# Splitting the last scale of a graph network's layer norm between GpSimd and ScalarE

## The chip, the cores and the metric

The kernel runs on one core of a Trainium2 chip. The metric is the device time of one execution in microseconds (us), the median of several runs. The engines of the core are TensorE (PE: matmuls; PEld: its weight loads), VectorE (DVE), ScalarE (ACT), GpSimd (POOL) and SyncE (SP, which issues DMAs). A q behind an engine's name means its sequencer, which waits and issues DMAs.

## The reference

There are 8 batches of 1024 nodes with 64 channels, and one 1024 x 1024 adjacency matrix that all batches share. Each batch is an attention over the nodes, mixed by the adjacency matrix, with a residual and a layer norm over the 64 channels:

```python
Q = x @ Wq.T + bq ; K = x @ Wk.T + bk ; V = x @ Wv.T
score = softmax(Q @ K.T, axis=1)
out = (score @ adj) @ V
y = x + out
result = (y - mean(y)) / sqrt(var(y) + 1e-5)        # over the 64 channels
```

Everything is float32.

## The kernel before

The 1024 nodes of a batch are 8 chunks of 128 nodes, which lie on the 128 partitions. A tile such as `y` is 128 x 8 x 64: eight chunks of 64 channels. The product of the adjacency matrix with the inputs of all batches (`ax`) is made once, early. Then the batches run as a pipeline: TensorE makes a batch's scores, chunk by chunk, VectorE takes their maxima and ScalarE their exponentials (`probs`, with sums), `ax` divided by those sums is `ax_scaled`, TensorE adds up `ax_scaled` times `probs` over the chunks (`aggregate`), ScalarE copies the sum out (`agg`), and TensorE multiplies it by the V weights (`mix`). VectorE adds the residual and makes mean and variance by batch-norm instructions (`stats`, `moments`), GpSimd centers and scales (`center`, `normalize`), and SyncE stores the batch.

Each engine runs its own list of instructions in the order in which they are written, and semaphores (`wait_ge`, `then_inc`) are the only order between engines. Nothing is planned at run time.

The last batch (number 7) has nothing behind it to hide its layer norm, so its nodes are cut into two parts (`LAST_PARTS`): part 0 has three of four column groups, which are 6 chunks, and part 1 has the fourth, 2 chunks. Each part is aggregated, copied, mixed and normalized by itself:

- TensorE: `aggregate_last` and `mix_last` for part 0, then for part 1.
- VectorE: `last_sums` (line 736 the residual, line 741 the statistics) and `last_moments_of` (line 748) for part 0, then for part 1; `last_reciprocals` (line 754) for part 0; centering of part 1 (line 765); `last_reciprocals` for part 1; scaling of part 1 (line 770).
- ScalarE: `copy_last` (line 583) for both parts, `root_last` (line 588) for both, each a square root of variance plus epsilon into `last_deviation`; then the store of part 0 on its own DMA queue (line 605), which waits for `last_normalized[0]`. Line 578 is a dummy square root, far ahead, and line 594 the square root of the batch before.
- GpSimd: centering of part 0 (line 873) when its moments are there, then scaling of part 0 by `last_rstd` (line 877), six chunks in one instruction, which sets `last_normalized[0]`.
- SyncE: the store of part 1 (line 311), which waits for `last_normalized[1]` from line 770, and then the wait for all stores, with which the kernel ends.

Of the kernel before, what the change touches and what calls it, by code (L numbers as in the profile page):

```python
# [8 lines left out]
ACT = mybir.ActivationFunctionType  # L9
# [3 lines left out]
B, N, C = 8, 1024, 64  # L13
P = 128
# [22 lines left out]
LATER_ADJ = ((3, 0, 24), (4, 0, 12), (4, 12, 24), (5, 0, 14), (5, 14, 24), (6, 0, 12), (6, 12, 24), (7, 0, 24))  # L37

LAST_PARTS = (range(0, 3), range(3, 4))

# [11 lines left out]
def gnn_resnorm_kernel(nc: bass.Bass, xT, xn, x_rows, adj_early, adjT, w_all, out):  # L54

    ctx = ExitStack()
    with ctx:
        def sb(name, shape, dt=F32):
            return ctx.enter_context(nc.sbuf_tensor(name, shape, dt))
# [4 lines left out]
        def sem(name):  # L64
            return ctx.enter_context(nc.semaphore(name))
# [37 lines left out]
        last_rstd = sb("last_rstd", [P, NCH])  # L103
# [29 lines left out]
        y = sb("y", [P, NCH, C])  # L133
# [69 lines left out]
        last_rstd_done = sem("last_rstd_done")  # L203
        last_centered = sem("last_centered")
        end_centered = sem("end_centered")
        last_normalized = [sem(f"last_normalized{i}") for i in range(2)]

        BURSTS = len(AGG_BURSTS)
# [13 lines left out]
        def chunks_of(part):  # L222

            return slice(HALVES * part[0], HALVES * (part[-1] + 1))

        def columns(part):
            return slice(part[0] * P, (part[-1] + 1) * P)
# [10 lines left out]
        def _(sp):  # L238
# [69 lines left out]

            part = LAST_PARTS[1]
            sp.wait_ge(last_normalized[1], 1)  # L310
            sp.dma_start(out[LAST][:, columns(part)], y[:, chunks_of(part), :]).then_inc(out_stored, 16)
            sp.wait_ge(out_stored, 16 * (LAST + len(LAST_PARTS)))

        @block.tensor
        def _(pe):
# [122 lines left out]
            def aggregate_last(i, chunks):  # L438

                part = LAST_PARTS[i]  # L440
                for j in chunks:
# [8 lines left out]
            def mix_last(i):  # L450
                pe.wait_ge(last_copied, i + 1)
                mix(LAST_PARTS[i], scores[0][:, i, :]).then_inc(last_mixed, 1)

            def mix(ks, into):


                for n, k in enumerate(ks):
                    for t in range(2):
                        at = k * P + t * C
                        last = nc.tensor.matmul(into[t * C:(t + 1) * C, n * P:(n + 1) * P],  # L460
                                                agg[:, at:at + C], wv_blocks, start=True, stop=True)
                return last
# [39 lines left out]
        def _(act):  # L502
# [56 lines left out]
            for b in range(HEAD):  # L559
                for i in range(BURSTS):  # L560

                    if group < NCH and (group - ADJ_BUFS, 24) in [(g, end) for g, _, end in LATER_ADJ[:b * BURSTS + i]]:
                        round_adj(group)
                        group += 1
                    exps(b, i)
# [14 lines left out]
            def copy_last(i):  # L580
                at = columns(LAST_PARTS[i])
                act.wait_ge(last_aggregated, i + 1)
                nc.scalar.activation(agg[:, at], last_into[i][:, 0:at.stop - at.start], ACT.Copy).then_inc(last_copied, 1)

            def root_last(i):
                at = chunks_of(LAST_PARTS[i])
                act.wait_ge(last_moments, i + 1)
                nc.scalar.activation(last_deviation[:, at], moments[:, at, 1], ACT.Sqrt,
                                     bias=eps_tile[:, 0:1]).then_inc(last_rooted, 1)
# [11 lines left out]
            root_last(0)  # L601
            root_last(1)
            part = LAST_PARTS[0]
            act.wait_ge(last_normalized[0], 1)
            act.dma_start(out[LAST][:, columns(part)], y[:, chunks_of(part), :]).then_inc(out_stored, 16)

        @block.vector
        def _(dve):
# [85 lines left out]
            for b in range(HEAD):  # L694
                for i in range(BURSTS):
                    maxima(b, i)
                    if i == 0:
                        split_next_qk(b)
                    if b == 1 and i == 0:
                        reciprocals(0)  # L700
                    if b * BURSTS + i < len(LATER_ADJ):
                        group, _, end = LATER_ADJ[b * BURSTS + i]
                        if end == 24:
                            copy_ax(group)
# [69 lines left out]
        def _(pool):  # L774
# [83 lines left out]
            for b in range(LAST):  # L858
# [4 lines left out]
                if b > 0:  # L863
# [6 lines left out]
            at = chunks_of(LAST_PARTS[0])  # L870
            span = [P, at.stop - at.start, C]
# [2 lines left out]
                                    ALU.subtract).then_inc(last_centered, 1)  # L874
            pool.wait_ge(last_rstd_done, 1)
            pool.wait_ge(last_centered, 1)
            nc.gpsimd.tensor_tensor(y[:, at, :], y[:, at, :], last_rstd[:, at].unsqueeze(2).broadcast_to(span),
                                    ALU.mult).then_inc(last_normalized[0], 1)

# [35 lines left out]
```

## Time and profile before

| | before |
|---|---|
| median of 3 runs | 176.13 us (175.98 to 176.79) |
| the profiled execution | 175.69 us |
| its span, first to last instruction | 173.9 us |
| PE busy | 166.7 us (96%) |
| PEld busy | 104.4 us (60%) |
| DVE busy | 127.4 us (73%) |
| ACT busy | 104.8 us (60%) |
| POOL busy | 72.1 us (41%) |
| granted TensorE clock, mean | 0.996 |

The times of instructions below are us from the start of the span. The busy shares are over the whole span; the change lies in its last four microseconds, so the views that matter are those of a stretch: the timeline (which lists instructions in order of time), the chain of waits (the work that ended last, followed back), and the groups of instructions by line and shape. The profiled execution is the one all rows come from; it is a little under the median of the three runs.

### The profile page before, as it was taken

The numbers are of one execution on the slowest core, as the hardware profiler recorded it, in microseconds if no ns is written. First come the engines' busy times: TensorE is split into PE (matmuls) and PEld (weight loads), VectorE is DVE, ScalarE is ACT, GpSimd is POOL, SyncE is SP. The second block draws the span as 40 slices with busy tenths as digits, with TensorE's granted clock in tenths as the row PEclk, the third lists the DMA queues.
The fourth block names the chain that finished last, engine by engine and source line by source line (L and its number), as shares of the span: only waits on it lengthen the run. The fifth ranks groups of instructions, "written<-read, shape, count | busy, mean of one in ns | idle before, by whom it ended". The sixth has DMA issues, their size and how long they took to land.

```text
span 173.9 us, 3112 instructions
## 1 busy us (share of the span) xinstructions
PE 166.7 (96%) x1176; PEld 104.4 (60%) x1176; DVE 127.4 (73%) x256; ACT 104.8 (60%) x180; POOL 72.1 (41%) x66
## 2 busy tenths in 40 slices
PE   7899999999999999999999999999999999999970
PEld 7687878888788788445454554454563544343550
DVE  0569357788798893788879969987996899244553
ACT  4567507487788753776955867786586587002220
POOL 0699990442705420040140644180073045918143
PEclk9999999999999999999999999999999999999998
DMA  5999790600160051307006034303601101221111
GB/s 139 339 391 404 193 302 28 169 4 0 39 144 4 0 126 34 147 0 181 0 36 149 0 99 124 82 2 100 147 0 60 60 4 62 60 78 43 64 62 60
DMA packets 9343, 17.11 MB, mean 98 GB/s; under 512 B 1264, under 2 KB 2672, under 8 KB 9328
## 3 DMA queue, kind: packets, MB, share of 16 engines
q1 hardware_dynamic: 9184, 16.72, 31.9%
q8 instruction: 9, 0.15, 0.3%
q10 hardware_dynamic: 144, 0.20, 0.3%
q14 instruction: 6, 0.05, 0.1%
HBM read 10.62 MB, written 2.10 MB: 73 GB/s over the span
## 4 chain that ended last, share of the span: by engine, by line
PE 92%; DMA 3%; DVE 2%; SPq 1%; ACT 1%; issue 0%; DVEq 0%
PE acc L433 29%; PE scores L364 28%; PE acc L418 16%; PE acc L377 6%; PE acc L460 4%; PE scores L326 3%; PE acc L444 3%; PE scores L377 3%; DMA x_nodes<-xn 3%; DVE stats L741 1%; PE scores L444 1%; SPq L249 0%; DVE y L736 0%; DVE moments L748 0%; PE scores L460 0%
## 5 line engine op out<-in xcount | busy, mean ns | idle before, releaser
L536 ACT ACTIVATE probs<-scores,neg_max 128x1024 f32<-128x1024 f32 x64 | 71.4, 1116 | 38.7 <-DVE neg_max L638 38.7
L638 DVE TENSOR_REDUCE neg_max<-scores 128x1 f32<-128x1024 f32 x64 | 75.0, 1216 | 11.2 <-PE scores L364 11.2
L433 PE MATMUL acc<-probs,ax_scaled 128*64 128x512 f32 x224 | 51.5, 597 | 0.0
L433 PEld LDWEIGHTS acc<-probs,ax_scaled 128*64 128x64 f32 x224 | 14.9, 136 | 26.2 <-issue 25.9
L811 POOL TENSOR_TENSOR ax_scaled<-ax,recip 128x512 f32<-128x512 f32 (+2 forms) x8 | 7.5, 937 | 47.4 <-DVE recip L655 38.1
L364 PE MATMUL scores<-qk_high 64*128 64x512 f32 x64 | 27.0, 422 | 0.0
L364 PE MATMUL scores<-qk_high,k_high 64*128 64x512 f32 x64 | 27.0, 422 | 0.0
L364 PE MATMUL scores<-qk_high,k_low 64*128 64x512 f32 x64 | 24.9, 389 | 0.0
L364 PE MATMUL scores<-qk_high,qk_low 64*128 64x512 f32 x64 | 24.9, 389 | 0.0
L364 PE MATMUL scores<-qk_low,qk_high 64*128 64x512 f32 x64 | 24.9, 389 | 0.0
L364 PE MATMUL scores<-qk_low,k_high 64*128 64x512 f32 x64 | 24.9, 388 | 0.0
L783 POOL TENSOR_TENSOR adj_low<-adj_raw,adj_high 128x1024 fp32r<-128x1024 f32 x5 | 12.0, 2396 | 18.2 <-ACT adj_high L516 18.2
L364 PEld LDWEIGHTS scores<-qk_high,k_high 64*128 64x128 f32 x64 | 11.7, 183 | 10.5 <-issue 8.5
L418 PE MATMUL acc<-xn_high,adj_high 64*128 64x512 f32 x80 | 15.8, 387 | 0.0
L418 PE MATMUL acc<-xn_low,adj_high 64*128 64x512 f32 x80 | 15.8, 387 | 0.0
L364 PEld LDWEIGHTS scores<-qk_high 64*128 64x128 f32 x64 | 11.7, 184 | 6.0 <-issue 2.4
L624 DVE SCALAR_TENSOR_TENSOR qk_low<-scores,weights,qk_high 128x512 fp32r<-128x512 f32 x16 | 11.3, 747 | 3.0 <-ACT qk_high L523 2.9
L364 PEld LDWEIGHTS scores<-qk_high,k_low 64*128 64x128 f32 x64 | 11.8, 184 | 1.4
L364 PEld LDWEIGHTS scores<-qk_high,qk_low 64*128 64x128 f32 x64 | 11.8, 184 | 1.2
L536 ACT ACTIVATION_READ_ACCUMULATOR probs<-scores,neg_max 128x1 f32 x64 | 12.5, 195 | 0.0
L364 PEld LDWEIGHTS scores<-qk_low,qk_high 64*128 64x128 f32 x64 | 11.8, 185 | 0.9
L364 PEld LDWEIGHTS scores<-qk_low,k_high 64*128 64x128 f32 x64 | 11.8, 185 | 0.5
(80 smaller groups left out, 251.0 us busy)
## 6 DMA issues: line engine op xcount, KB each, us to landing
adj_raw<-adjT SPq DMA_DIRECT2D x5, 512.0 KB, 6.6
x_nodes<-xn SPq DMA_DIRECT2D x8, 256.0 KB, 5.3
x_half<-xT SPq DMA_DIRECT2D x8, 256.0 KB, 3.2
k_high<-qk_high SPq DMA_DIRECT2D x16, 128.0 KB, 2.3
k_low<-qk_low SPq DMA_DIRECT2D x16, 128.0 KB, 2.3
x_own<-x_rows SPq DMA_DIRECT2D x8, 256.0 KB, 2.6
out<-normed SPq DMA_DIRECT2D x7, 256.0 KB, 2.0
early_raw<-adj_early SPq DMA_DIRECT2D x8, 192.0 KB, 5.1
```

The lines of the kernel that those rows point to most:

```text
L326: last = nc.tensor.matmul(projection(batch)[:, h, :], left[rows(h), :], right[rows(h), :], start=(n == 0), stop=(n == len(products) - 1))
L364: last = nc.tensor.matmul(buffer_of(j)[:, h, :], keys(own, other, par, h, j), queries[rows(h), par, h, :], start=(n == 0), stop=(n == len( ...
L377: return nc.tensor.matmul(early_into[group], early(left, group, k), right[:, k, :], start=start, stop=stop)
L418: last = nc.tensor.matmul(acc[:, h, :], left[rows(h), k * P:(k + 1) * P], right[rows(h), k, :], start=(at == 0), stop=(at == len(products) ...
L433: last = nc.tensor.matmul(acc[rows(h), b % 2, :], ax_scaled[:, b % 2, j, :], probs[:, b % HEAD, j, h * BANK:(h + 1) * BANK], start=(j == 0 ...
L444: last = nc.tensor.matmul(last_into[i][rows(h), 0:len(part) * P], ax_scaled[:, LAST % 2, j, :], probs[:, LAST % HEAD, j, at:at + len(part) ...
L460: last = nc.tensor.matmul(into[t * C:(t + 1) * C, n * P:(n + 1) * P], agg[:, at:at + C], wv_blocks, start=True, stop=True)
L536: nc.scalar.activation(probs[:, par, j, :], buffer_of(j)[:, :, :].rearrange("p h m -> p (h m)"), ACT.Exp, bias=neg_max[:, par, j:j + 1], a ...
L624: nc.vector.scalar_tensor_tensor(out=qk_low[:, batch % 2, h, :], in0=projection(batch)[:, h, :], scalar=bias[:, h:h + 1], in1=bits(qk_high ...
L638: nc.vector.tensor_reduce(neg_max[:, batch % HEAD, j:j + 1], buffer_of(j)[:, :, :].rearrange("p h m -> p (h m)"), AX_X, ALU.max, negate=Tr ...
L783: nc.gpsimd.tensor_tensor(adj_low[:, n % ADJ_BUFS, :], adj_raw[:, n, :], bits(adj_high[:, n % ADJ_BUFS, :]), ALU.subtract).then_inc(adj_sp ...
L811: last = nc.gpsimd.tensor_tensor(ax_scaled[:, b % 2, at, :], ax[:, at, b * C:(b + 1) * C], recip[:, b % 2, at].unsqueeze(2).broadcast_to([ ...
```

## The change

In part 0 of the last batch GpSimd's scaling instruction covers chunks 0 to 2 in place of 0 to 5. ScalarE scales chunks 3 to 5, one activation (Copy, with `last_rstd` of the chunk as the scale of each partition) for each chunk, behind its two square roots and in front of the store of part 0. ScalarE waits for the centering by GpSimd and for the reciprocal by VectorE ahead of these; the last of them sets a new semaphore `last_scaled`, and the store waits for it and, as before, for GpSimd's `last_normalized[0]`.

```diff
+POOL_SCALES = slice(0, 3)
+ACT_SCALES = range(3, 6)
...
+        last_scaled = sem("last_scaled")
...
             root_last(0)
             root_last(1)
             part = LAST_PARTS[0]
+            act.wait_ge(last_centered, 1)
+            act.wait_ge(last_rstd_done, 1)
+            for k in ACT_SCALES:
+                last = nc.scalar.activation(y[:, k, :], y[:, k, :], ACT.Copy, scale=last_rstd[:, k:k + 1])
+            last.then_inc(last_scaled, 1)
+            act.wait_ge(last_scaled, 1)
             act.wait_ge(last_normalized[0], 1)
             act.dma_start(out[LAST][:, columns(part)], y[:, chunks_of(part), :]).then_inc(out_stored, 16)
...
             pool.wait_ge(last_rstd_done, 1)
             pool.wait_ge(last_centered, 1)
+
+            at = POOL_SCALES
+            span = [P, at.stop - at.start, C]
             nc.gpsimd.tensor_tensor(y[:, at, :], y[:, at, :], last_rstd[:, at].unsqueeze(2).broadcast_to(span),
                                     ALU.mult).then_inc(last_normalized[0], 1)
```

## Rows read from the trace of the kernel before

**Rows 1.** The page's chain that ended last, share of the span by engine.
```profile
PE 92%; DMA 3%; DVE 2%; SPq 1%; ACT 1%; issue 0%; DVEq 0%
```

**Rows 2.** The chain of waits, 165 to 174 us: start, us, what.
```profile
170.46 0.18 DVE last_rstd L754
...
170.66 0.62 DVE y L770
```

**Rows 3.** Timeline of the tail: start, us, engine, line, operation, tiles, shapes [idle before].
```profile
168.07 0.28 ACT L583 ACTIVATE agg<-scores 128x128 f32<-128x128 f32 x1 [1.85 <-PE scores L444]
...
169.33 0.83 POOL L873 TENSOR_TENSOR y<-y,moments 128x384 f32<-128x384 f32 x1 [2.07 <-DVE moments L748]
169.35 0.30 ACT L588 ACTIVATE last_deviation<-moments,eps_tile 128x6 f32<-128x6 f32 x1 [1.00 <-DVE moments L748]
...
170.01 0.16 DVE L754 RECIPROCAL last_rstd<-last_deviation 128x6 f32<-128x6 f32 x1
170.13 0.30 ACT L588 ACTIVATE last_deviation<-moments,eps_tile 128x2 f32<-128x2 f32 x1 [0.49 <-DVE moments L748]
170.13 0.29 DVE L765 TENSOR_TENSOR y<-y,moments 128x128 f32<-128x128 f32 x1
170.31 0.83 POOL L877 TENSOR_TENSOR y<-y,last_rstd 128x384 f32<-128x384 f32 x1
...
170.66 0.62 DVE L770 TENSOR_TENSOR y<-y,last_rstd 128x128 f32<-128x128 f32 x1
171.17 0.40 ACTq L605 DMA_DIRECT2D out<-y  x1
171.31 0.33 SPq L311 DMA_DIRECT2D out<-y  x1
```

**Rows 4.** Timeline, around 157 us, GpSimd and VectorE.
```profile
157.08 1.05 POOL L820 TENSOR_TENSOR cent<-y,moments 128x512 f32<-128x512 f32 x1 [4.29 <-DVE moments L674]
157.12 1.56 DVE L723 TENSOR_TENSOR ax_scaled<-ax,recip 128x512 f32<-128x512 f32 x1
```

**Rows 5.** SyncE's own waits, 150 to 175 us: total us, times, longest.
```profile
SPq L57 <- DMA out<-y: 1.8, 1, 1.8
```

**Rows 6.** DMA issues by line: KB each, median us to landing.
```profile
out<-y ACTq DMA_DIRECT2D x1, 192.0 KB, 2.0
out<-y SPq DMA_DIRECT2D x1, 64.0 KB, 2.2
```

**Rows 7.** GpSimd's groups by shape: busy us, mean ns | idle before.
```profile
L811 POOL TENSOR_TENSOR ax_scaled<-ax,recip 128x448 f32<-128x448 f32 x1 | 0.9, 937 | 3.0 <-DVE ax L633 3.0
...
L811 POOL TENSOR_TENSOR ax_scaled<-ax,recip 128x64 f32<-128x64 f32 x1 | 0.3, 292 | 6.3 <-DVE ax L633 6.3
```

**Rows 8.** ScalarE's groups by shape: busy us, mean ns | idle before.
```profile
L523 ACT ACTIVATE qk_high<-scores,weights 128x512 fp32r<-128x512 f32 x16 | 10.1, 684 | 1.0 <-PE scores L326 1.0
...
L573 ACT ACTIVATE agg<-acc 128x512 f32<-128x512 f32 x7 | 4.1, 592 | 11.6 <-PE acc L433 11.6
...
L578 ACT ACT_TABLE_LOAD x1 | 1.3, 1283 | 0.0
L583 ACT ACTIVATE agg<-acc 128x384 f32<-128x384 f32 x1 | 0.5, 491 | 0.4 <-PE acc L444 0.4
...
L583 ACT ACTIVATE agg<-scores 128x128 f32<-128x128 f32 x1 | 0.3, 277 | 1.9 <-PE scores L444 1.9
```

**Rows 9.** Timeline of ScalarE, two activations of line 523 in a row.
```profile
27.82 1.26 ACT L523 ACTIVATE qk_high<-scores,weights 128x512 fp32r<-128x512 f32 x2
```

**Rows 10.** Stretches behind 171.2 us: busy by engine, PEclk, DMA share, GB/s.
```profile
171.20:173.90 2.70, 0.00 (x0) 0.00 (x0) 0.08 (x1) 0.00 (x0) 0.00 (x0) 0.76 0.29 97
...
171.90:172.10 0.20, 0.00 (x0) 0.00 (x0) 0.00 (x0) 0.00 (x0) 0.00 (x0) 1.00 0.12 46
...
172.70:172.90 0.20, 0.00 (x0) 0.00 (x0) 0.00 (x0) 0.00 (x0) 0.00 (x0) 0.50 0.81 223
172.90:173.10 0.20, 0.00 (x0) 0.00 (x0) 0.00 (x0) 0.00 (x0) 0.00 (x0) 0.50 0.04 10
```

## The prediction

> **What bounds the kernel now.** I read the page's own chain of waits first. Of the span, 92% is TensorE [rows 1], and the change touches no instruction of TensorE, so all of it concerns the few microseconds behind TensorE's last matmul. The closer view of the same chain [rows 2] ends in VectorE (behind ScalarE's second root a reciprocal at 170.46, and then the scale of line 770 from 170.66 to 171.28), and not in GpSimd, whose scale is the thing that is split.
>
> The timeline of the tail [rows 3] shows why the two still belong together. GpSimd's scale (line 877) runs from 170.31 to 170.31 + 0.83 = 171.14, and ScalarE issues the store of the first part at 171.17. VectorE's scale of the second part (line 770) starts at 170.66 and needs 0.62, to 171.28; SyncE issues the second store at 171.31. The same shape of operation with the same kind of broadcast operand, line 765, took 0.29, most of it while GpSimd did nothing. So 0.33 of line 770 is not its own work: it ends 171.28 - 171.14 = 0.14 behind GpSimd. The same pair stands at 157 us [rows 4]: GpSimd's line 820 runs to 157.08 + 1.05 = 158.13, and VectorE's line 723, a multiply of 512 columns, begins at 157.12 and takes 1.56, to 158.68, which is 0.55 behind GpSimd, four times the 0.14 for four times the columns. I read it so: a VectorE tensor_tensor with both operands in SBUF moves nothing while GpSimd's tensor_tensor runs, and then takes about 0.14 per 128 columns.
>
> SyncE then waits 1.8 us for the last store [rows 5]; the stores land 2.0 us (192 KB, ScalarE's) and 2.2 us (64 KB, SyncE's) after their issue [rows 6]. The span ends at 173.9, the profiled execution at 175.69, 1.8 outside the span.
>
> **The change part by part.** Everything up to 170.31 stays: the three ScalarE scales stand behind both roots in ScalarE's order, so neither reciprocal of VectorE moves.
>
> GpSimd removes three of six chunks. The nearest rows are 64 columns at 0.292 and 448 at 0.937 [rows 7], and 384 at 0.828 [rows 3]: from 64 to 384 that is 0.536 / 320 = 1.675 ns a column. For 192 columns: 0.292 + 128 x 0.001675 = 0.506. It ends at 170.31 + 0.51 = 170.82, 0.32 sooner. Nothing is queued behind it.
>
> VectorE's line 770 then ends at the later of 170.82 + 0.14 = 170.96 and 170.66 + 0.29 = 170.95, so at 170.96, and SyncE issues 0.03 later, at 170.99 instead of 171.31: **0.32 sooner**. The floor of 0.29 is reached at the same point, so a still shorter GpSimd scale would give nothing more here.
>
> ScalarE adds three activations of 128x64 with a scale per partition. No row has one, so bounds. Line 583 took 0.491 for 384 columns and 0.277 for 128 [rows 8], 0.836 ns a column, so 64 columns are 0.277 - 64 x 0.000836 = 0.223 from PSUM and with no operand per partition. Line 523, which has a bias per partition, took 0.684 where line 573 of equal width took 0.592 [rows 8]: 0.092 more. I take 0.223 + 0.092 = 0.32 each. Two of line 523 in a row need 1.26 together [rows 9], not 1.37: the next starts 0.11 before the last has ended. So the first scale can start at 170.43 - 0.11 = 170.32, each next one 0.21 later, and the third ends at 170.32 + 2 x 0.21 + 0.32 = 171.06. Both its inputs are there by then: the reciprocal ends at 170.17 and the centering at 169.33 + 0.83 = 170.16 [rows 3].
>
> No table load comes with them: the Copy of line 583 at 168.07 is followed by the Sqrt of line 588 at 169.35 [rows 3], and the only load of the tail is the 1.283 of line 578 [rows 8], ahead of both, so Copy and Sqrt live on one table.
>
> Then ScalarE has a wait on its own semaphore, and the old wait on GpSimd, done at 170.82. Only its store is queued behind these. The store followed GpSimd's end by 0.03 (171.17 - 171.14); GpSimd itself needed 0.15 from the end of line 873 to the start of line 877 with two waits between [rows 3]. I take 0.1 for the pair. The first store is issued at 171.16, between 170.85 (activations of 0.22 that step by 0.11, so that GpSimd's end decides) and 171.53 (0.32 each and no overlap: 170.43 + 0.96 + 0.14). Before it was 171.17: **no change**.
>
> The stores meet on the same 16 DMA engines. They are busy for 0.29 x 2.7 = 0.78 us in all between 171.2 and the end, nearly idle until 172.1 (0.12 in the last 0.2 us), still at 0.81 from 172.7 to 172.9, and done soon after 172.9 (0.04 in the next 0.2 us) [rows 10]. Today ScalarE's 192 KB come first and SyncE's 64 KB queue behind them. If SyncE issues 0.17 ahead of ScalarE, its quarter of the work (0.2 us) fills engines that stand idle now, and the end is set by ScalarE's 192 KB: 171.16 + 0.9 to its first data (now 172.1 - 171.17) + 0.58 (three quarters of 0.78) = 172.64, plus what is left over of SyncE's 0.2, so 172.64 to 172.84 against some 172.95 now. That is a gain of 0.1 to 0.3; I take **0.2**, since the two issues are close and the engines share.
>
> Sum: 175.69 - 0.2 = 175.49 for a profiled execution. The median of the three runs shown is 176.13, 0.44 above that execution, and the runs spread over 175.98 to 176.79; I carry the 0.2 to the median: 176.13 - 0.2 = **175.9**. Ends from the unknown costs: 0.32 sooner at best (ScalarE at its lower bound, both stores 0.32 earlier: 175.8), 0.3 later at worst short of a table load (the second rival: 176.4).
>
> **The rivals.**
> First, a shift of the end is swallowed by the DMA engines: the first store, unmoved at 171.17, carries three quarters of the bytes, and the engines begin when its data do. For it: they are at 0.8 or more until 172.9 [rows 10], so the second store's earlier issue buys only a new order. Against it: they are idle before 172.1, when the second store's data could now come. Time: 176.1.
>
> Second, the other side: ScalarE becomes the end. If the activations don't overlap, the third ends at 170.43 + 3 x 0.32 = 171.39, and behind two waits the first store goes at 171.53, 0.36 later than now. It would land 2.0 later, at 173.53 [rows 6], against 171.31 + 2.2 = 173.51 now, so even; with 0.1 more in each of the three, for an operand per partition whose price no row shows at this width, it is 0.3 later. It decides as soon as the three take over about 1.0 us together. Against it is the overlap of rows 9; for it, that no row shows three short ones in a row. Time: 176.1 to 176.4, so 176.3.
> The Trainium skill ("ScalarE: Activation LUTs", Rules for kernel authors) speaks for this rival: it budgets about 0.3 us for every activation and 0.83 ns an element. By that estimate the three are 3 x 0.353 = 1.06 us, the store would go at about 171.6, and the time would be 176.3. The trace agrees on the slope (0.836) and on the long copies, but its rows run into each other by 0.11.
>
> Third, the scale per partition costs a reload of ScalarE's function table: 1.283 [rows 8], and the store goes 1.3 later: 177.4. The Copy between the load for Sqrt and the Sqrts speaks against it.
>
> Fourth, the change doesn't free VectorE: line 770 is slow for a reason of its own. The second store stays at 171.31 and the end with it: 176.1. Against it stand the 0.29 of line 765 and the pair at 157 us; I put it with the first rival.
>
> **How the numbers follow.** What a measurement can tell here from no change is about 0.5%, 0.88 us; the forecast, both unchanged cases and the ScalarE case all lie inside. Forecast (175.9) 0.55; unchanged (first and fourth rival, 176.1) 0.22; ScalarE late (176.3) 0.17; table load (177.4) 0.03; the remaining 0.03 for a median that falls by over 0.5% for a reason that no row shows. So faster 0.03, same 0.93, slower 0.04 (the table load, and a little of a very slow ScalarE). The range has the best end (175.8) and ScalarE's worst (176.4), each widened by about 0.35, half of the 0.8 by which the three runs lie apart and a little less: 175.4 to 176.7.
>
> **What would show it.** In the timeline of the changed kernel: GpSimd's scale at 0.50 to 0.52; line 770's successor at 0.29 to 0.31 and ending 0.14 behind GpSimd; three activations of about 0.32 each that start 0.2 apart; SyncE's store issued at about 170.99, ahead of ScalarE's at about 171.16; the last landing 0.1 to 0.3 sooner. Wrong would be a table load in the tail, a store of ScalarE after 171.4, or a VectorE scale still at 0.5 or more with GpSimd's already over.

## The result

| | before | after |
|---|---|---|
| median of 22 runs each | 175.52 us (175.25 to 176.79) | 175.16 us (174.52 to 176.07) |
| the profiled execution | 175.69 us | 175.37 us |
| its span | 173.9 us | 173.5 us |
| start of GpSimd's last scale to the end of the span | 3.56 us | 3.17 us |

The ratio of after to before is 0.9974 (95% interval 0.9963 to 0.9986), which is 0.46 us with 0.25 to 0.65 about it. The kernel is faster, by less than the 0.5% that the prediction called no change. Each ratio below is to the kernel before, run beside it; the ratios leave out one execution of 192.28 us in e1 and one of 430.53 us in e8, which were in a slow state. The last line of the table is called T below. It is the better measure for hundredths of a microsecond: GpSimd's last scale starts anywhere from 169.94 to 171.06 in the traces of this study (e5 aside), although no edit touches what lies ahead of it, and T leaves that out. The two traces of the kernel before (3.56 and 3.58) and the two of the changed kernel (3.17 and 3.18) agree within 0.02.

The tail in the timeline of after (columns as in [rows 3]; line 877 is now 890, 770 is 780, 605 is 615, 311 is 315):

```profile
170.20 0.29 DVE L775 TENSOR_TENSOR y<-y,moments 128x128 f32<-128x128 f32 x1
170.20 0.30 ACT L592 ACTIVATE last_deviation<-moments,eps_tile 128x2 f32<-128x2 f32 x1 [0.49 <-DVE moments L758]
170.38 0.51 POOL L890 TENSOR_TENSOR y<-y,last_rstd 128x192 f32<-128x192 f32 x1
170.40 0.81 ACT L611 ACTIVATE y<-y,last_rstd 128x64 f32<-128x64 f32 x3
170.53 0.17 DVE L764 RECIPROCAL last_rstd<-last_deviation 128x2 f32<-128x2 f32 x1
170.73 0.30 DVE L780 TENSOR_TENSOR y<-y,last_rstd 128x128 f32<-128x128 f32 x1
171.06 0.33 SPq L315 DMA_DIRECT2D out<-y  x1
171.24 0.37 ACTq L615 DMA_DIRECT2D out<-y  x1
```

Everything stands 0.07 later than before from the start, so read it from the start of GpSimd's scale. That took 0.83 and takes 0.51. VectorE's scale took 0.62 and takes 0.30. SyncE's store went 1.00 after that start and goes 0.68 after it; ScalarE's went at 0.86 and goes at 0.87. The order of the two stores has turned round.

ScalarE's group of three, by shape (busy us, mean ns):

```profile
L611 ACT ACTIVATE y<-y,last_rstd 128x64 f32<-128x64 f32 x3 | 0.8, 333 | 0.0
```

Three of 0.333 in 0.81: each starts 0.24 behind the one before. No table load stands among them. The chain of waits of after ends in ScalarE where it ended in VectorE [rows 2]:

```profile
170.20 0.09 ACT last_deviation L592
170.29 0.12 issue
170.40 0.81 ACT y L611 x3
```

The DMA issues of after, KB each and us to landing, against [rows 6]:

```profile
out<-y ACTq DMA_DIRECT2D x1, 192.0 KB, 1.9
out<-y SPq DMA_DIRECT2D x1, 64.0 KB, 1.6
```

Both land sooner behind their issue than before (2.0 and 2.2). The stretches of after (DMA share is the last number but one), against [rows 10]:

```profile
171.90:172.10 0.20, 0.00 (x0) 0.00 (x0) 0.00 (x0) 0.00 (x0) 0.00 (x0) 1.00 0.85 243
...
172.50:172.70 0.20, 0.00 (x0) 0.00 (x0) 0.00 (x0) 0.00 (x0) 0.00 (x0) 1.00 0.88 323
172.70:172.90 0.20, 0.00 (x0) 0.00 (x0) 0.00 (x0) 0.00 (x0) 0.00 (x0) 1.00 0.07 16
```

The 16 DMA engines stood at 0.12 from 171.9 to 172.1 and at 0.81 from 172.7 to 172.9; now these are 0.85 and 0.07. Counted from the start of GpSimd's scale, the work has moved to the front by about a quarter of a microsecond.

### The profile page after: what moved, and what is told of

Read it like the earlier page. It is cut to its first block, busy times and chain, and to the rows that moved or that the text cites. A ratio compares the mean times of both kernels' runs of the same rounds, so it can differ in the third digit from the quotient of the medians.

```text
span 173.5 us, 3117 instructions
## 1 busy us (share of the span) xinstructions
PE 167.1 (96%) x1176; PEld 106.2 (61%) x1176; DVE 125.9 (73%) x256; ACT 105.4 (61%) x183; POOL 71.5 (41%) x66
## 4 chain that ended last, share of the span: by engine, by line
PE 92%; DMA 3%; DVE 2%; ACT 1%; SPq 1%; issue 0%; DVEq 0%
PE acc L437 29%; PE scores L368 28%; PE acc L422 16%; PE acc L381 6%; PE acc L464 4%; PE scores L330 3%; PE acc L448 3%; PE scores L381 3%; DMA x_nodes<-xn 3%; DVE stats L751 1%; PE scores L448 1%; SPq L253 0%; ACT y L611 0%; DVE y L746 0%; DVE moments L758 0%
```

## The experiments

Theories: that the gain comes of VectorE no longer standing behind GpSimd (**held**), against the sharing of the first part's scale as such (**split**); and that the end is set by the two stores' common use of the DMA engines (**sharing**), against the last issue and a fixed time (**issue**).

The packets of the two or three last stores, in us from the start of GpSimd's (first) last scale; "lag" is from the end of the last data to the last landing, and from there to the end of the span it is 0.39 or 0.40 in every run, so that T is the sum of the last data, the lag and 0.4:

| run | issues (KB) | first data | last data | lag | T |
|---|---|---|---|---|---|
| before | ScalarE 0.86 (192), SyncE 1.00 (64) | 1.77 | 2.66 | 0.50 | 3.56 |
| after | SyncE 0.68 (64), ScalarE 0.87 (192) | 1.51 | 2.42 | 0.35 | 3.17 |
| e1 | as after | 1.51 | 2.44 | 0.34 | 3.18 |
| e2 | SyncE 0.67 (64), ScalarE 0.86 (192) | 1.50 | 2.43 | 0.35 | 3.17 |
| e3 | ScalarE 0.87 (192), SyncE 0.94 (64) | 1.77 | 2.66 | 0.55 | 3.61 |
| e4 | ScalarE 0.54 (192), SyncE 0.68 (64) | 1.44 | 2.34 | 0.51 | 3.25 |
| e5 | ScalarE 0.92 (256) | 1.80 | 2.62 | 0.35 | 3.37 |
| e6 | SyncE 0.76 (160), ScalarE 0.87 (96) | 1.59 | 2.48 | 0.36 | 3.23 |
| e7 | ScalarE 0.63 (64), SyncE 0.75 (192) | 1.53 | 2.44 | 0.35 | 3.19 |
| e8 | SyncE 0.68 (64), ScalarE 0.70 (192) | 1.50 | 2.41 | 0.35 | 3.15 |
| e9 | ScalarE 0.86 (256) | 1.73 | 2.56 | 0.35 | 3.31 |
| e10 | ScalarE 0.54 (192), SyncE 1.31 (64) | 1.41 | 2.49 | 0.47 | 3.36 |
| e11 | ScalarE 0.87 (128), SyncE 0.95 (128) | 1.76 | 2.65 | 0.46 | 3.51 |
| e12 | SyncE 0.42 (64), ScalarE 0.63 (64), SyncE 0.89 (128) | 1.25 | 2.25 | 0.37 | 3.03 |
| e13 | as before | 1.77 | 2.67 | 0.51 | 3.58 |
| e14 | SyncE 0.68 (64) | 1.51 | 1.86 | 0.38 | 2.64 |
| e15 | SyncE 0.53 (192), ScalarE 0.74 (64) | 1.36 | 2.27 | 0.44 | 3.11 |

**e1, the changed kernel again.**

> The changed kernel itself, to have it beside the others on one chip. T is the time from the start of GpSimd's scale of the first part to the end of the span: 3.56 us in the trace of before, 3.17 in the trace of after. Expected under either theory: T 3.15 to 3.20, ratio to before 0.996 to 0.999.

T 3.18, ratio 0.9979 (0.9965 to 0.9993). It repeats.

**e2, VectorE freed and nothing split.** On the kernel before:

```diff
-            nc.vector.tensor_tensor(y[:, at, :], y[:, at, :], moments[:, at, 0:1].broadcast_to(span),
+            centered_end = scores[0][:, 1, 0:P].rearrange("p (k c) -> p k c", c=C)
+            nc.vector.tensor_tensor(centered_end, y[:, at, :], moments[:, at, 0:1].broadcast_to(span),
...
-            nc.vector.tensor_tensor(y[:, at, :], y[:, at, :], last_rstd[:, at].unsqueeze(2).broadcast_to(span),
+            nc.vector.tensor_tensor(y[:, at, :], centered_end, last_rstd[:, at].unsqueeze(2).broadcast_to(span),
```

> The kernel before, GpSimd scaling all six chunks, ScalarE none; only VectorE's centered second part goes into PSUM, so that its scale has one operand in SBUF in place of two. Held theory (all of the gain comes from VectorE's scale no longer standing behind GpSimd's): the scale takes about 0.30 in place of 0.62, SyncE's store goes 0.68 after the start of GpSimd's scale in place of 1.00, ScalarE's stays at 0.86, and T falls from 3.56 to 3.17 as in the changed kernel, ratio 0.996 to 0.999. Split theory (what counts is that the first part's scale is shared): T stays at 3.56, ratio 1.000.

The timeline of e2:

```profile
170.24 0.83 POOL L878 TENSOR_TENSOR y<-y,last_rstd 128x384 f32<-128x384 f32 x1
170.59 0.29 DVE L771 TENSOR_TENSOR y<-scores,last_rstd 128x128 f32<-128x128 f32 x1
170.91 0.33 SPq L311 DMA_DIRECT2D out<-y  x1
171.10 0.37 ACTq L605 DMA_DIRECT2D out<-y  x1
```

GpSimd's scale is as long as before, 170.24 to 171.07, and VectorE's, which runs from 170.59 to 170.88 right beside it, takes 0.29. T is 3.17, the ratio 0.9980 (0.9970 to 0.9989): all of the gain of the changed kernel, without ScalarE and without a shorter GpSimd. The split theory falls; the split bought its gain only by letting VectorE go. The Trainium skill ("SBUF — State Buffer", Who interferes with whom) says that a VectorE instruction with two SBUF inputs contends with a GpSimd instruction that reads SBUF, and that one with at most one SBUF input does not, outside the modes that use two ports. The traces agree: 0.62 in the kernel before, 0.29 here.

**e3, the stores issued together.** On the changed kernel, SyncE's store waits for `last_scaled` too:

```diff
             sp.wait_ge(last_normalized[1], 1)
+            sp.wait_ge(last_scaled, 1)
```

> The changed kernel, with SyncE's store of the second part held until ScalarE's scales are done, so that both stores are issued together, 0.87 to 0.93 after the start of GpSimd's scale. Sharing theory (the last landing came sooner because the small store was through before the large one used the DMA engines): the two mix again and T goes back to 3.4 to 3.6, with the last landing 2.1 to 2.3 behind the issues. Issue theory (the end is the last issue and a fixed 1.9): T 3.17 to 3.25.

```profile
171.35 0.39 ACTq L616 DMA_DIRECT2D out<-y  x1
171.43 0.33 SPq L316 DMA_DIRECT2D out<-y  x1
...
out<-y ACTq DMA_DIRECT2D x1, 192.0 KB, 2.1
out<-y SPq DMA_DIRECT2D x1, 64.0 KB, 2.3
```

These are timeline and DMA issues of e3. VectorE is as free as in the changed kernel and ScalarE's issue is unmoved, and the whole gain is gone: T 3.61, ratio 1.0019 (1.0003 to 1.0035). So freeing VectorE pays only through the earlier second store. Of the 0.44 that T is longer than in the changed kernel, 0.24 lies in the last data and 0.20 in the lag. The ratio is some 0.3 us worse than T accounts for; the tail doesn't show where from.

**e4, GpSimd's share alone.** The changed kernel without the loop over `ACT_SCALES`, its waits and `last_scaled`; it leaves chunks 3 to 5 unscaled.

> The changed kernel without ScalarE's three scales (chunks 3 to 5 of the last batch stay centered and unscaled). GpSimd ends 0.51 after its start, ScalarE's store of 192 KB goes at about 0.54, SyncE's of 64 KB at 0.68: the order of before, all of it some 0.32 sooner. Sharing theory: the small store queues behind the large one again, so T is 3.56 - 0.32 = 3.24, no better than the changed kernel although both stores go sooner or as soon. Issue theory (last issue and 1.9): T 2.98.

T 3.25, ratio 0.9985 (0.9971 to 0.9998). Both stores go no later than in the changed kernel, and the end comes 0.08 later than there. That is the sharing theory's number, but not its reason: the data are done 0.08 sooner than in the changed kernel (2.34 against 2.42), and a lag of 0.51 in place of 0.35 more than eats that.

**e5 and e9, one store.**

```diff
-            sp.dma_start(out[LAST][:, columns(part)], y[:, chunks_of(part), :]).then_inc(out_stored, 16)
...
             act.wait_ge(last_normalized[0], 1)
-            act.dma_start(out[LAST][:, columns(part)], y[:, chunks_of(part), :]).then_inc(out_stored, 16)
+            act.wait_ge(last_normalized[1], 1)
+            act.dma_start(out[LAST], y[:, :, :]).then_inc(out_stored, 16)
```

> The changed kernel with one store of all eight chunks on ScalarE's queue, behind its own scales, GpSimd's and VectorE's: the same 256 KB, issued at about 0.87 after the start of GpSimd's scale, the moment at which e3 issued its two stores together (T 3.606, data done 1.79 after the first issue, last landing 0.55 behind the last data). If the late landing there came of two stores whose ends mix, one store lands some 0.35 behind its last data, as the single stores of the earlier batches do, and T is 3.25 to 3.35. If it comes of the bytes alone, T is 3.5 to 3.6.

> e5 once more, since TensorE's granted clock was 0.566 in it. All eight chunks in one store at 0.87 to 0.92 after the start of GpSimd's scale: data done 0.82 after the first data, last landing 0.35 behind the last data as in e5, T 3.30 to 3.37. If the 0.35 was a product of that run's clock: 0.5 and T 3.5.

e5 took 282.74 us at a granted TensorE clock of 0.566, and nothing but the tail is read from it; e9 ran at 0.991. Their T is 3.37 and 3.31, the lag 0.35 in both. The same bytes in one store issued as late as e3's two land 0.3 sooner than those.

**e6, e7 and e8, other shares.** e6 and e7 deal the bytes out anew, e8 keeps the two parts:

```diff
# e6; in e7 ScalarE has chunks 0 and 1, and VectorE is freed as in e2
+POOL_SCALES = slice(3, 6)
+ACT_SCALES = range(0, 3)
...
+            sp.wait_ge(last_normalized[0], 1)
             sp.wait_ge(last_normalized[1], 1)
+            sp.dma_start(out[LAST][:, 3 * C:], y[:, 3:, :]).then_inc(out_stored, 16)
...
+            act.dma_start(out[LAST][:, 0:3 * C], y[:, 0:3, :]).then_inc(out_stored, 16)
# e8, with VectorE freed as in e2
+POOL_SCALES = slice(0, 4)
+ACT_SCALES = range(4, 6)
```

> The changed kernel with the bytes dealt out by who is ready first: ScalarE scales chunks 0 to 2 and stores those alone (96 KB, at 0.87), GpSimd scales chunks 3 to 5, and SyncE stores chunks 3 to 7 (160 KB, at 0.68). If the end is set by the DMA engines' work from the first issue on, the data are done 0.1 sooner than in the changed kernel and T is 3.05 to 3.15. If mixed ends cost 0.15 at the landing, that eats it: T 3.15 to 3.3.

> As e6, with ScalarE scaling and storing chunks 0 and 1 (64 KB, at about 0.63), GpSimd scaling chunks 2 to 5 (ends at 0.61), VectorE's scale freed through PSUM as in e2, and SyncE storing chunks 2 to 7 (192 KB, at about 0.68). Both stores go 0.2 sooner than ScalarE's in the changed kernel. By the work of the DMA engines alone T is about 2.95; with mixed ends 3.1 to 3.35.

> The changed kernel with GpSimd scaling four chunks and ScalarE two, and VectorE's scale freed through PSUM: ScalarE's store of 192 KB goes at about 0.64 and SyncE's of 64 KB at 0.68, both as early as or earlier than in the changed kernel, and together, as in e3 but 0.24 sooner. Sharing theory: T 3.606 - 0.24 = 3.37, slower than the changed kernel. Issue theory: T about 2.97.

Ratios: e6 0.9990 (0.9975 to 1.0005), e7 0.9981 (0.9963 to 0.9998), e8 0.9982 (0.9967 to 0.9997). e6 alone isn't shown to be faster than the kernel before. In e6 and e7 SyncE's store, which now waits for two engines, went 0.07 to 0.08 later than I had worked out. T is 3.23 and 3.19, inside what I had put down to ends that mix, but not for that reason: the two stores' data end 0.29 and 0.46 apart and the lag is 0.36 and 0.35; the first data came no sooner than in the changed kernel, at 1.59 and 1.53 against 1.51. e8 refuted both numbers. Its tail in the timeline:

```profile
170.67 0.29 DVE L781 TENSOR_TENSOR y<-scores,last_rstd 128x128 f32<-128x128 f32 x1
170.99 0.33 SPq L315 DMA_DIRECT2D out<-y  x1
171.01 0.38 ACTq L615 DMA_DIRECT2D out<-y  x1
```

ScalarE's 192 KB went 0.17 sooner than in the changed kernel and only 0.02 behind SyncE's 64 KB, and the end hardly moved: last data at 2.41 in place of 2.42, T 3.15. This is neither the issue theory (2.97) nor stores that spoil each other by being close (3.37). The column of first data has it: from the first data of the first store to the last data there pass 0.89 to 0.93 in before, after, e1 to e4, e6 to e8 and e11, whoever issues what. Two stores of 256 KB together take the DMA engines 0.9 us, and when the first data come decides when the last are done. That holds while the second store's data come before the first store's are through; in e10 they come after that, and 1.08 pass.

**e10, e11, e13, e14, e15: the lag.** The other part of T is the lag, 0.50 to 0.55 in before, e3 and e4, and 0.34 to 0.36 in the others so far.

```diff
# e10, on e4
             act.dma_start(out[LAST][:, columns(part)], y[:, chunks_of(part), :]).then_inc(out_stored, 16)
+            nc.scalar.activation(agg[:, 0:C], zeros[:, 0:C], ACT.Copy).then_inc(last_scaled, 1)
...
             sp.wait_ge(last_normalized[1], 1)
+            sp.wait_ge(last_scaled, 1)
# e11, ScalarE scales chunks 0 to 2 and GpSimd 3 to 5; SyncE waits for all three engines
+            sp.dma_start(out[LAST][:, 4 * C:], y[:, 4:, :]).then_inc(out_stored, 16)
...
+            act.dma_start(out[LAST][:, 0:4 * C], y[:, 0:4, :]).then_inc(out_stored, 16)
# e14, on the changed kernel
-            act.dma_start(out[LAST][:, columns(part)], y[:, chunks_of(part), :]).then_inc(out_stored, 16)
# e15, on e4: SyncE takes LAST_PARTS[0] and waits for last_normalized[0]; ScalarE takes LAST_PARTS[1] and waits for both
```

> The kernel of e4 (chunks 3 to 5 unscaled), with SyncE's store of 64 KB held behind one activation that ScalarE runs after it has issued its own store: the large store at 0.54, the small one at about 1.23, so that the small one is last by far and its data lie alone. Before, e3 and e4 have the last landing 0.50 to 0.55 behind the last data, the other runs 0.35. If that is because the two stores end within 0.15 of each other, it is 0.35 here, and T is 3.15 to 3.2. If it is because the small store is issued behind the large one, it is 0.5, and T is 3.3 to 3.35.

> The changed kernel with two equal stores of 128 KB, issued together at about 0.87 and 0.94 (ScalarE's chunks 0 to 3, SyncE's chunks 4 to 7, held as in e3). Both end together. If ends close to each other cost the landing, the last landing is 0.5 to 0.55 behind the last data, T about 3.6 as in e3. If it needs a small store behind a large one, it is 0.35, T about 3.4.

> The kernel before once more, to see whether its landing is the same in a second trace: the last landing 0.504 behind the last data in the first one. If that is a property of the kernel: 0.45 to 0.55 again, T 3.5 to 3.6. If it was chance: anything from 0.35 on.

> The changed kernel without ScalarE's store (chunks 0 to 5 of the last batch are not stored), so that SyncE's 64 KB are the only data. If a store of 64 KB lands late by itself: 0.47 to 0.55 behind its last data. If only a store in front of it makes it late: 0.35 to 0.40.

> As e4 (chunks 3 to 5 unscaled, the large store first and the small one behind it), with the queues exchanged: SyncE stores the 192 KB at about 0.54, ScalarE the 64 KB at about 0.69. If a small store behind a large one lands late on any queue: 0.47 to 0.55 behind the last data, T 3.2 to 3.3. If it is SyncE's queue behind ScalarE's that is late: 0.35, T 3.05 to 3.1.

e10 had 0.47 although the stores' data end 0.41 apart, so close ends are not needed. e11 had 0.46 with two equal stores, so a small one behind a large one isn't needed either. The lag of the kernel before repeats (0.51 in e13), a small store alone has 0.38 (e14), and with the queues exchanged it is 0.44 (e15), between the two answers. The distance of the two stores' last data sorts all traces of two stores but one: 0.05 to 0.20 apart, the lag is 0.44 to 0.55 (before, e3, e4, e11, e13, e15); 0.29 to 0.57 apart, it is 0.34 to 0.36 (after, e1, e2, e6, e7, e8). The exception is e10, and whether its 0.47 would come again is not shown. What sets the lag stays open: it repeats for the kernel before, the changed kernel and the single store, which were traced twice, and neither size nor queue nor the ends' distance alone sorts all of them.

**e12, an attempt at a faster kernel.** The first store goes as early as can be:

```diff
+POOL_SCALES = (slice(0, 2), slice(4, 6))
+ACT_SCALES = range(2, 4)
...
+            sp.wait_ge(last_normalized[0], 1)
+            sp.dma_start(out[LAST][:, 0:2 * C], y[:, 0:2, :]).then_inc(out_stored, 16)
+            sp.wait_ge(last_normalized[0], 2)
+            sp.wait_ge(last_normalized[1], 1)
+            sp.dma_start(out[LAST][:, 4 * C:], y[:, 4:, :]).then_inc(out_stored, 16)
...
+            act.dma_start(out[LAST][:, 2 * C:4 * C], y[:, 2:4, :]).then_inc(out_stored, 16)
```

(and VectorE freed as in e2)

> An attempt at a faster kernel: in e2, e6, e7, e8 and the changed kernel alike the data are done 0.89 to 0.93 after the first data of the first store, so the first store must go sooner. GpSimd scales chunks 0 and 1 (ends at 0.40; SyncE stores them at 0.43), ScalarE chunks 2 and 3 (stores them at 0.63), GpSimd then chunks 4 and 5 (ends at 0.77), VectorE 6 and 7, freed through PSUM as in e2, and SyncE stores chunks 4 to 7 at about 0.80. If the DMA engines' work from the first data decides, the data are done at about 1.26 + 0.95 = 2.2 and T is 2.95 to 3.05, ratio about 0.997. If the last issue decides, T is 0.80 + 1.9 + 0.4 = 3.1.

```profile
171.06 0.76 POOL L892 TENSOR_TENSOR y<-y,last_rstd 128x128 f32<-128x128 f32 x2
171.09 0.57 ACT L613 ACTIVATE y<-y,last_rstd 128x64 f32<-128x64 f32 x2
171.22 0.17 DVE L765 RECIPROCAL last_rstd<-last_deviation 128x2 f32<-128x2 f32 x1
171.42 0.29 DVE L782 TENSOR_TENSOR y<-scores,last_rstd 128x128 f32<-128x128 f32 x1
171.49 0.33 SPq L314 DMA_DIRECT2D out<-y  x1
171.69 0.37 ACTq L616 DMA_DIRECT2D out<-y  x1
171.95 0.35 SPq L317 DMA_DIRECT2D out<-y  x1
```

The timeline has the first store 0.43 behind the start of GpSimd's first scale, as worked out, and the last at 0.89 in place of 0.80. The data are done at 2.25, 1.00 behind the first, and T is within the 2.95 to 3.05 of the first data's answer; 1.9 and 0.4 behind the last issue would have been 3.19. T is 3.03, the shortest of all that store everything, and the ratio 0.9961 (0.9936 to 0.9985). Its interval overlaps that of the changed kernel, so by the time alone it isn't shown to beat that one; by T it is 0.14 shorter.

## Why the prediction was wrong

The time forecast was 175.9, in 175.4 to 176.7; measured was 175.16, below the range. The mechanism of the prediction came as described: VectorE was freed, the second store went sooner, and its data filled idle DMA engines. Two terms of the sum failed by their size, the level from which it counts and the 0.2 for the stores. Of the 0.77 between 175.93 and 175.16, 0.61 is the level and 0.16 the gain (0.36 between the medians).

- **The level**, the larger step that failed. I carried the gain to the median of three runs, 176.13. Over 22 runs the same kernel's median is 175.52: two of the three lay above 176.1, and the profiled execution of 175.69, which was before my eyes, was nearer the truth. The range, widened by 0.35 for just this, was too narrow below. Had the sum stood on the profiled execution (175.49), it would have been 0.33 off. That would have been luck in part, as one execution can lie as far away: e12's profiled one took 175.91, the median of its 12 is 175.19.
- **GpSimd's shorter scale**: 0.506 forecast, 0.506 measured. Right.
- **VectorE's scale at its floor**: forecast 0.29 to 0.31, ending 0.14 behind GpSimd; measured 0.30, ending 0.15 behind. SyncE's store 0.68 after GpSimd's start, forecast and measured. e2 showed the cause, and the fourth rival, that VectorE's scale is slow for a reason of its own, fell.
- **ScalarE's three scales**: forecast 0.32 each in steps of 0.21, measured 0.333 in steps of 0.24; the store at 0.85 forecast (171.16 less 170.31), 0.87 measured. That the store came so near was luck in part. The scales ended 0.84 behind GpSimd's start where 0.75 was forecast, and the pair of waits took 0.03 where 0.1 was. The second rival, that ScalarE becomes the end by running them one behind the other, did not come, nor did the third, a table load. The Trainium skill's budget ("ScalarE: Activation LUTs", Rules for kernel authors) gives an estimate of 0.353 for one, near the 0.333, but three in a row took 0.81 and not 1.06. On the long copies the trace did not agree with it as the prediction said: line 573 took 0.592 for 512 columns and line 583 0.491 for 384 [rows 8], 0.13 under the 0.725 and 0.619 that the budget would give.
- **The stores**, the other step that failed. The sum took 0.2 from a range of 0.1 to 0.3 for the DMA engines' earlier start. That part measured 2.66 - 2.42 = 0.24, inside it. The rest of the way, from the last data to the landing, I had left as it was; it fell from 0.50 to 0.35, for a cause that stays open. Both together are 0.39 in T, twice the term of the sum and more than the 0.32 that the prediction had as its best end. By itself this would have left the time inside the range. That the second store's earlier issue fills idle engines was right, and e8 makes it sharper: it is the first data that counts, and ScalarE's issue had room to spare.
- **The first rival**, that the DMA engines swallow the shift, fell because SyncE's store is now the first, and the DMA engines start with its data: 1.51 in place of 1.77.

## What to carry to other kernels

Where a VectorE tensor_tensor with both inputs in SBUF runs beside GpSimd's, look whether it ends just behind GpSimd (0.15 in the kernel before); if so, try one input in PSUM, which freed it in e2 and gave the whole gain of the split with two instructions changed. At the end of a kernel, ask when the first byte of the last stores starts to move rather than when the last store is issued: e3 loses the gain of the split with no engine slower, and e8 issues the large store 0.17 sooner for 0.02. Then look at the lag too: the first byte of e4 moves 0.07 sooner than that of the changed kernel, and its end comes 0.08 later. And a change worth tenths of a microsecond should be read from a part of the span like T, as the median of a few runs, or one execution, can be off by more than the change is worth.

## What the runs showed that I had not expected

- The time from the last data to the last landing isn't one number: 0.34 to 0.38 in ten of the traces, 0.44 to 0.55 in seven, repeatable for the kernels traced twice (0.50 and 0.51 for before, 0.35 and 0.34 for after), with no single cause found.
- Two stores of 256 KB together take 0.89 to 0.93 us from the first data to the last, if their data overlap, and one store of 256 KB takes 0.82 to 0.83 (e5, e9).
- A short activation on 128x64 takes 0.333, but the next starts 0.24 behind it.
